# A sort inside a graph kernel: other digits, paired comparisons, attributes split once, loads divided at partition 112

### Which function is being tuned?

```python
def L0(x, rbf, ei):                       # row = src, col = dst
    filt = silu(rbf @ Wf1 + bf1) @ Wf2 + bf2          # from the 20 attributes
    agg = segment_sum(x[col] * filt, row, num_segments=50000)
    h = silu(agg @ Wu1 + bu1) @ Wu2 + bu2
    return x + gamma * (h - mean(h)) * rsqrt(var(h) + 1e-5) + beta
def L1(x, src, dst):
    e = relu((x[dst] - x[src]) @ theta_w.T + theta_b + x[src] @ phi_w.T + phi_b)
    out = segment_max(e, dst, num_segments=50000)
    return where(isfinite(out), out, 0)
x = layernorm(x + L0(x, edge_attr_20, [src, dst]))
x = layernorm(x + L1(x, src, dst))
```

### What was edited?

The low digit now chooses the row of the table (two halves of 128 rows) and the high digit the column, so that the table is 2x196 wide and not 2x256. One comparison over four sub-tiles replaces four comparisons, with each digit written twice so that the last dimension is a pair. The rounding of the table to bf16 moves from VectorE to ScalarE. GpSimd no longer splits the attributes tile by tile; ScalarE and GpSimd do it for all tiles at once during the count. Loads of 127 partitions are divided into 112 and 15. The last-edge table is transposed on TensorE before it is stored.

```diff
 # loads (SyncE; the same for the ScalarE queue's key loads, next_dst and attributes)
+        CUT = FULL // 16 * 16                      # FULL = 127, CUT = 112
-            sp.dma_start(key_i[0:FULL, 0, :], src[0:FULL * COLS]...)
+            for lo, hi in ((0, CUT), (CUT, FULL)):
+                sp.dma_start(key_i[lo:hi, 0, :], src[lo * COLS:hi * COLS]...)
 # attributes (GpSimd): attr_parts(t), 6 instructions a tile, goes out of the second pass
+            for j in range(2):
+                for q in range(SPLITS):            # SPLITS = 7, CH = 28
+                    pool.wait_ge(sort_s[0]["attr_cast"], j * SPLITS + q + 1)
+                    pool.tensor_tensor(attr_s[:, q*CH:(q+1)*CH, :], attr_s[:, q*CH:(q+1)*CH, :],
+                                       attr_p[:, q*CH:(q+1)*CH, (0, 3)[j], :], ALU.subtract)
-            pipeline(pool, NT, 2, [(0, attr_parts), (3, scatter_payload(0, sort_s[0], sorted0))])
+            pipeline(pool, NT, 2, [(0, scatter_payload(0, sort_s[0], sorted0))])
 # TensorE
-                        mm = pe.matmul(tab_bank[0:min(P, HI - c * P), c * LO:(c + 1) * LO],
-                                       hot_hi[:, s, g, c * P:min((c + 1) * P, HI)], hot_lo[:, s, g, :], ...)
+                        mm = pe.matmul(tab_bank[:, c * HI:(c + 1) * HI], row_hot[:, s, g, c * P:(c + 1) * P],
+                                       col_hot[:, s, g, :], ...)
+                def last_rows_in(t):               # for the first tile only: 4 transposes of cnt_s
+                def base_in(t):                    # the same two matmuls as before, as a stage of lag 1
 # ScalarE
+            for j in range(3):
+                for q in range(SPLITS):
+                    wait(act, sort_s[0]["attr_left"], (j - 1) * SPLITS + q + 1 if j else 0)
+                    act.copy(attr_p[:, q*CH:(q+1)*CH, (0, 3, 5)[j]:(3, 5, 6)[j], :], attr_s[...] broadcast)
+                def table_high(t):
+                    act.wait_ge(so["added"], t.n)  # (base_in for the first tile)
+                    wait(act, so["looked_up"], 2 * (t.n - 1))
+                    act.copy(tab_hi[:, s, :], tab_bank[:, 0:2 * HI]).then_inc(so["tab_hi_ready"], 1)
-                    pipeline(act, NT, 2, [(2, lay_out), (1, silu_h1), (0, high_copy), (0, attr_copy)])
+                    pipeline(act, NT, 2, [(2, table_high), (2, lay_out), (1, silu_h1), (0, high_copy),
+                                          (0, attr_copy), (1, last_rows_out)])
 # VectorE
-                for g in range(SUB):
-                    dve.tensor_scalar(hot_hi[:, s, g, 0:HI], iota_b[:, 0:HI], parts[:, s, 0, g:g + 1], ...is_equal)
+                dve.tensor_tensor(row_hot[:, s, :, :].rearrange("p g (k b) -> p g k b", b=2),
+                                  numbers(LO), digits(s, 0, LO), ALU.is_equal)
-                for g in range(SUB):
-                    mm = dve.tensor_scalar(hot_lo[:, s, g, :], iota_b[:, :], parts[:, s, 1, g:g + 1], ...is_equal)
+                dve.tensor_tensor(col_hot[:, s, :, :].rearrange("p g (k b) -> p g k b", b=2),
+                                  numbers(HI), digits(s, 1, HI), ALU.is_equal)
                 def prepare(t):
-                    for e in range(SUB):
-                        mm = dve.scalar_tensor_tensor(out=earlier[:, s, e, e*P:(e+1)*P], ..., in1=before_b[:, :],
-                                                      op0=ALU.is_equal, op1=ALU.mult)
-                        if e < SUB - 1:
-                            mm = dve.tensor_scalar(earlier[:, s, e, (e+1)*P:TE], ..., ALU.is_equal)
+                    for e in range(SUB):
+                        mm = dve.tensor_scalar(earlier[:, s, SUB-1-e, e*P:TE], row_line[:, s, e*P:TE], ..., ALU.is_equal)
+                    # then one multiply of the four 128x128 squares by before_b
+                    dve.tensor_tensor(own, own, before_b[...] broadcast, ALU.mult)
                 def read_table(t):
-                    dve.tensor_scalar(tab_hi[:, s, :], tab_bank[:, :], ROUND, ROUND, ALU.add, ALU.subtract)
                     dve.wait_ge(so["tab_hi_ready"], t.n + 1)
-                    dve.tensor_tensor(tab_lo[:, s, :], tab_bank[:, :], tab_hi[:, s, :], ALU.subtract)
+                    dve.tensor_tensor(tab_lo[:, s, :], tab_bank[:, 0:2 * HI], tab_hi[:, s, :], ALU.subtract)
```

More of the change, by code:

```diff
@@ L96, in build @@
     HI = PAD_KEY // LO + 1
-    assert EP < SKIP - 1 and P < HI
+    assert EP < SKIP - 1 and HI % 4 == 0 and LO == 2 * P
     assert N <= PAD_KEY < LO * LO and KC == 2 and D == LO
@@ L185, in build @@
         msg = msg_hot[:, :].rearrange("p (c e) -> p c e", c=KC)
[L186 to L189, removed]
+        row_hot = msg_hot[:, :].bitcast(BF16).rearrange("p (s g k) -> p s g k", s=2, g=SUB)
+        col_hot = sb("col_hot", [P, 2, SUB, HI], BF16)
+        twice = sb("twice", [P, 2, 2, SUB, 2], BF16)
+        row_line = sb("row_line", [P, 2, TE], BF16)
+        row_hot_t = sb("row_hot_t", [P, 2, 2, TE], BF16)
         acc_earlier = sb("acc_earlier", [P, 2 * SUB * D])
@@ L193, in build @@
         earlier = acc_earlier[:, :].bitcast(BF16).rearrange("p (s g e) -> p s g e", s=2, g=SUB)
[L194 to L197, removed]
+        tab_hi = sb("tab_hi", [P, 2, 2 * HI], BF16)
+        tab_lo = sb("tab_lo", [P, 2, 2 * HI], BF16)
+        cnt_s = sb("cnt_s", [P, 2, HI])
+        incl = sb("incl", [P, 2, HI])
         tot = sb("tot", [P, 2])
         off = sb("off", [P, 2])
-        base = sb("base", [P, 2, LO])
+        base = sb("base", [P, 2, HI])
         place_f = sb("place_f", [P, 2, SUB])
         place_i = sb("place_i", [P, 2, SUB], I32)
-        picked = sb("picked", [P, SUB, LO], BF16)
+        picked = sb("picked", [P, SUB, HI], BF16)
         pay_t = sb("pay_t", [P, 2, SUB, W0])
@@ L331, in build @@
         REST = E - FULL * COLS
+        CUT = FULL // 16 * 16
+        SPLITS = 7
+        CH = COLS // SPLITS
+        assert CH * SPLITS == COLS
         def halves(a):
@@ L454, in _ @@
             pool.tensor_tensor(cols[:, 4, :], cols[:, 2, :], cols[:, 3, :], ALU.add).then_inc(s_w2, 1)
[L455 to L459, removed]
+            pool.wait_ge(s_const, 12)
+            pool.wait_ge(s_src_in, 48)
+            pool.wait_ge(s_key_in, 16 * 12)
             pool.tensor_copy(pay[:, 1, :, 1], other_i[:, 0, :])
@@ L464, in _ @@
             mm.then_inc(s_pay, 1)
[L465 to L476, removed]
-                    pool.nop(nofuse=True)
[L478 to L489, removed]
+            for j in range(2):
+                for q in range(SPLITS):
+                    pool.wait_ge(sort_s[0]["attr_cast"], j * SPLITS + q + 1)
+                    pool.nop(nofuse=True)
+                    pool.tensor_tensor(attr_s[:, q * CH:(q + 1) * CH, :], attr_s[:, q * CH:(q + 1) * CH, :],
+                                       attr_p[:, q * CH:(q + 1) * CH, (0, 3)[j], :],
+                                       ALU.subtract).then_inc(sort_s[0]["attr_left"], 1)
             def scatter_payload(a, so, table):
@@ L595, in add_counts @@
                     for c in range(2):
-                        mm = pe.matmul(tab_bank[0:min(P, HI - c * P), c * LO:(c + 1) * LO], hot_hi[:, s, g, c * P:min((c + 1) * P, HI)],
-                                       hot_lo[:, s, g, :], start=False, stop=(g == SUB - 1 and c == 1),
+                        mm = pe.matmul(tab_bank[:, c * HI:(c + 1) * HI], row_hot[:, s, g, c * P:(c + 1) * P],
+                                       col_hot[:, s, g, :], start=False, stop=(g == SUB - 1 and c == 1),
                                        skip_group_check=True)
@@ L614, in place_edges @@
                           skip_group_check=True).then_inc(so["offset"], 1)
[L615 to L618, removed]
+                def base_in(t):
+                    if t.k is None and t.c == 0:
+                        pe.wait_ge(so["prefix"], 6)
+                        pe.matmul(tab_bank[:, 0:HI], ident[:, :], base[:, 0, :], start=True, stop=False,
+                                  skip_group_check=True)
+                        pe.matmul(tab_bank[:, HI:2 * HI], ident[:, :], base[:, 1, :], start=False, stop=False,
+                                  skip_group_check=True).then_inc(so["base_in"], 1)
                 def high_rows(t):
@@ L632, in attr_rows @@
                     for g in range(SUB):
-                        mm = pe.transpose(attr_bank[:, g * P:(g + 1) * P], attr_c[:, t.slot(2), g, :], ident_b[:, :])
+                        mm = pe.transpose(attr_bank[0:G * len(PAIRS), g * P:(g + 1) * P],
+                                          attr_p[:, bass.ds(t.n * SUB + g, 1), :, :].rearrange("p a k g -> p (a k g)"),
+                                          ident_b[:, :])
                     mm.then_inc(so["attr_bank"], 1)
+                def last_rows_in(t):
+                    if t.k is None and t.c == 0:
+                        pe.wait_ge(s_vector, 3)
+                        for j, rows in enumerate((P, HI - P)):
```

(139 more changed lines are left out.)

95 lines of the change are left out of this document (41 added, 54 removed).

### What does the profiler show before the change?

One profiled execution on the slowest core, in us unless ns is written; L12 is line 12 of the kernel. 1 busy time (PEld: TensorE's weight loads), 2 busy tenths in 40 slices (PEclk: granted clock), 3 DMA queues, 4 the chain that ended last, 5 costly groups with the idle time before them and its releaser, 6 DMA issues.

```text
span 2311.8 us, 35203 instructions
## 1 busy us (share of the span) xinstructions
PE 1891.4 (82%) x8206; PEld 1195.7 (52%) x8271; DVE 1671.4 (72%) x5642; ACT 1015.0 (44%) x2163; POOL 1477.6 (64%) x1703
## 2 busy tenths in 40 slices
PE   5599999995999999868787788837877788777874
PEld 3488888883666666523333333324544455544552
DVE  7899999995999999878888888825444444444443
ACT  0033333321444434447777777734443444444442
POOL 2167777775454444277777777737777777777773
PEclk9899999997999999989999999969888888888887
DMA  1011111125666666359999999942333333333331
GB/s 53 35 55 65 67 65 62 63 72 168 189 179 178 185 178 198 124 171 333 342 340 340 342 340 332 346 135 73 81 87 92 94 94 96 97 99 99 98 99 46
DMA packets 242132, 353.22 MB, mean 153 GB/s; under 512 B 109307, under 2 KB 167475, under 8 KB 241962
## 3 DMA queue, kind: packets, MB, share of 16 engines
q1 hardware_dynamic: 149842, 185.21, 25.0%
q0 software_dynamic: 65856, 141.45, 19.4%
q10 hardware_dynamic: 26392, 26.09, 3.3%
HBM read 210.72 MB, written 180.54 MB: 169 GB/s over the span
## 4 chain that ended last, share of the span: by engine, by line
PE 23%; POOL 21%; issue 18%; DMA 15%; DVE 12%; ACT 4%; another core or an unknown queue 4%; SPq 1%; POOLq 1%; DVEq 0%; ACTq 0%
POOL gathered_all L508 6%; DMA layer_all<-d_sorted,node_i 5%; PE bank L651 5%; DMA gathered_all<-in_x_dram,ends_i 4%; POOL layer_all L545 4%; POOL out_dram L517 4%; POOL node_x_all L508 3%; PE bank L816 3%; PE bank L818 3%; DVE layer_all L1214 3%; POOL sorted L500 2%; DMA out_dram<-node_x_all 2%; DMA node_x_all<-x_tab,ends_i 2%; PE bank L797 2%
## 5 line engine op out<-in xcount | busy, mean ns | idle before, releaser
L545 POOL DMA_INDIRECT layer_all<-d_sorted,node_i x392 | 391.2, 998 | 125.7 <-issue 107.0
L508 POOL DMA_INDIRECT gathered_all<-in_x_dram,ends_i x196 | 201.2, 1026 | 222.4 <-DVE ends_i L1150 170.7
L779 PE MATMUL bank<-layer_all,ident 128*128 128x512 f32 x392 | 201.3, 638 | 97.8 <-DVE layer_all L1290 97.7
L1375 DVE TENSOR_TENSOR_SCAN layer_all<-same_row,layer_all,bank 128x512 f32<-128x512 f32 x96 | 122.9, 1280 | 211.5 <-PE bank L818 211.5
L500 POOL DMA_INDIRECT sorted<-pay_t,place_i x196 | 195.3, 997 | 84.8 <-issue 72.7
L945 ACT ACTIVATE node_x_all<-bank,neg,inv 128x256 f32<-128x256 f32 x392 | 224.5, 573 | 56.4 <-DVE neg L1321 56.4
L517 POOL DMA_INDIRECT out_dram<-layer_all,tail_i x196 | 195.6, 998 | 79.5 <-issue 56.7
L508 POOL DMA_INDIRECT gathered_all<-x_tab,ends_i x196 | 188.4, 961 | 90.2 <-issue 60.7
L947 ACT ACTIVATE layer_all<-bank,neg,inv 128x256 f32<-128x256 f32 x392 | 225.7, 576 | 0.0
L508 POOL DMA_INDIRECT node_x_all<-x_tab,ends_i x196 | 185.2, 945 | 59.7 <-issue 57.9
L816 PE MATMUL bank<-h_xt,w_dst 128*128 128x512 f32 x392 | 217.0, 637 | 0.0
(11 more groups left out here) (186 smaller groups left out, 3934.3 us busy)
## 6 DMA issues: line engine op xcount, KB each, us to landing
node_x_all<-in_x_dram SPq DMA_DIRECT2D x97, 512.0 KB
x_tab<-layer_all SPq DMA_DIRECT2D x97, 512.0 KB, 3.8
out_dram<-node_x_all SPq DMA_DIRECT2D x97, 512.0 KB, 5.0
edge<-sorted SPq DMA_DIRECT2D x49, 520.0 KB, 4.3
d_sorted<-layer_all ACTq DMA_DIRECT2D x49, 512.0 KB, 3.2
layer_all<-d_sorted,node_i POOLq DMA_INDIRECT x392
sorted<-pay_t,place_i POOLq DMA_INDIRECT x196, 2.5
gathered_all<-in_x_dram,ends_i POOLq DMA_INDIRECT x196
```

The source lines that it names most:

```text
L508: pool.indirect_dma_start(out=to[:, g, :], out_offset=None, in_=table, in_offset=bass.IndirectOffsetOnAxis(ap=idx[g], axis=0)).then_inc(do ...
L545: pool.indirect_dma_start(out=node_d[0:rows, s, j, :], out_offset=None, in_=d_sorted, in_offset=bass.IndirectOffsetOnAxis(ap=node_i[0:rows ...
L779: pe.matmul(z[i], ident[0:rows, 0:rows], node_d[0:rows, s, 2 * i:2 * i + 2, :].rearrange("p a d -> p (a d)"), start=False, stop=True).then ...
```

### What were the times without the change?

| | |
|---|---|
| median of 3 runs | 2308.59 us (2308.18 to 2311.73) |
| the profiled execution: its own time, its span | 2313.53 us, 2311.8 us |
| busy over the span: PE, DVE, ACT, POOL | 82%, 72%, 44%, 64% |
| 50 to 100 us (count): PE, DVE, ACT, POOL busy | 32.29, 48.41, 0.00, 0.00 of 50 us; DMA 28 GB/s |
| 200 to 250 us (second pass): PE, DVE, ACT, POOL busy | 49.68, 49.30, 16.23, 36.08 of 50 us; TensorE's granted clock 1.00 |
| 600 to 800 us (layer 0): PE, DVE busy | 195.57, 184.88 of 200 us |

### What did the forecast say?

VectorE was taken to bound the count, and a ring of waits through VectorE, TensorE and ScalarE the second pass. Savings of 32 us ahead of that pass and 12 us in it sum to 44 us: 2265 us, between 2234 and 2284.

### Faster or slower?

Change in run time: -1.2%.

The changed kernel takes 2282.49 us (median of 4 runs, 2280.64 to 2283.28); the kernel before took 2309.37 us beside it (2308.18 to 2311.73). The ratio is 0.988, with a 95% interval of 0.9868 to 0.9892: 26.9 us less. The two profiled executions lie 31.3 us apart (2313.53 us of time and 2311.8 us of span before, 2282.21 us and 2280.5 us after). The one of before was 4 us above its median, so the traces show some 4 us more than the medians.

A forecast was written before the change was run, and what follows sets the result against it.

The forecast's parts named there:

- about 32 us come ahead of the second pass: Sort, before its second pass: divided loads (about 8 us), first keys some 5 us earlier and whole-tile comparisons (19 us) save about 32 us.
- the term of the comparisons: Count in the sort, bound by VectorE: whole-tile comparisons take about 1.2 us a tile instead of 1.58, saving 19 us over 49 tiles.
- the first keys come 5 us earlier: Start of the sort: divided loads bring the first keys some 5 us earlier.
- the end of ScalarE's wait gives 8 us: Ahead of the second pass: divided loads end GpSimd's 81.1 us key-load wait, ScalarE's stuck queue and VectorE's 7.2 us wait; about 8 us.
- a new ring, not TensorE, sets the pace of the second pass: Second pass: VectorE's tile, TensorE's attribute transposes, ScalarE's attribute copy and rounding wait on each other in turn, about 7.85 us a tile.
- this ring gives 0.25 us a tile, 12 us in all: Second pass: the pace falls from 8.1 us a tile to the ring's 7.85, saving 0.25 us over each of 49 tiles, 12 us.
- TensorE itself needs 7.2 us a tile: Second pass: 34 matmuls lose 60 of 256 columns, 0.87 us a tile less, leaving TensorE 7.2 us of the 8.1.
- a looser ring: Second pass: if the ring of waits binds less than read, TensorE's 7.2 us a tile give up to 30 us more.
- the paired comparisons might run at one element a cycle: Opposite case: count about 2.1 us a tile, ring about 9.1 us, kernel near 2370 us; slower was given a chance of 0.05.

### Why was the prediction right in direction and too high in size?

The main cause of the gain of 26.9 us (2309.37 to 2282.49 us, ratio 0.988) is an earlier start of the second pass of the sort, by 20.6 us in the traces. The larger part of that is the division of the 127-partition loads: put alone into the kernel before, it brought that start forward by 11.0 us and the time down by 11.5 us (2312.95 to 2301.46 us). What kept the gain small are two losses: in the count GpSimd's subtractions hold up VectorE, and in the second pass a ring of waits takes up nearly all that TensorE and VectorE no longer have to do.

The forecast was 2265 us, between 2234 and 2284 us. The measured time lies 1.5 us inside the slow end. No term of the forecast stood for the loss in the count, which is worth 16.8 us by span, and part of the gain in the second pass came from a place that the forecast had not looked at; that the time stayed inside is in part luck.

- **That about 32 us come ahead of the second pass: the direction held, the size did not (20.6 us).** The step that failed is the term of the comparisons. They were to save 0.38 us x 49 = 19 us. Whole-tile comparisons do run at 1.16 us a tile instead of 1.58 us, as forecast, but the count became only 4.5 us shorter (96.81 - 14.48 = 82.3 us against 88.65 - 10.83 = 77.8 us). The prediction did not ask what the attribute split does to VectorE once it moves under the count: for 23.1 us GpSimd runs 14 subtractions of 1.69 us, and in that time a tile of comparisons takes 3.32 us. Without these subtractions the count took 61.4 us, the second pass began 16.4 us earlier and the kernel took 2265.21 us. The Trainium skill ("SBUF — State Buffer", section "Who interferes with whom") says that a VectorE instruction with two SBUF inputs contends with a GpSimd instruction that reads SBUF, and that whichever issues first has the shared ports for its whole instruction while the other is blocked. By that rule the trace agrees for the 1024-element comparison, which has two inputs: it takes 1.76 us instead of 0.69 us beside the subtractions, and 1.77 us once more at 23.08 us, beside an addition of GpSimd (22.95 to 24.30 us). It does not settle the rest: the 784-element comparison has two inputs as well and keeps 0.55 us, and the cast, with one input, grows from 0.17 to 1.24 us.
- **That the first keys come 5 us earlier: 3.65 us.** They were there 8.1 us earlier (4.76 instead of 12.90 us), but VectorE's first instruction on them then took 4.45 us, against 0.27 us before, and ended only when GpSimd's memsets did.
- **That the end of ScalarE's wait gives 8 us: 12.4 us.** From the finished count to the first table subtraction it is now 8.4 us and was 20.8 us. The division alone gives 8.9 us of it; the rest comes with the narrower table and the later computation of the shift, which were not run by themselves.
- **That a new ring, not TensorE, sets the pace of the second pass: the mechanism is right, its size was put too low.** The ring goes from VectorE's last addition through TensorE's attribute transposes, ScalarE's copy and ScalarE's rounding to VectorE's first subtraction of the next tile. It was put at 7.85 us a tile and takes 8.12 us: VectorE's part was put at 6.1 us and is 6.19 us, the way round at 1.75 us and is 1.97 us. The four transposes take 0.66 us in the ring, and 0.39 us in the kernel with the ring opened. With the rounding moved ahead of ScalarE's copies, and nothing else, the pace is 7.26 us and the kernel takes 2244.39 us.
- **That this ring gives 0.25 us a tile, 12 us in all: it gives next to nothing a tile, and the 8.7 us that the pass gained (393.3 to 384.6 us) are mostly something else.** From the third to the 30th distance between table subtractions the kernel before took 8.15 us a tile on average and the changed kernel 8.12 us. Of the 8.7 us 1.5 come in the first two distances and 6.3 in the last 18, where the kernel before slowed to 8.31 us a tile and the changed kernel did not. That the pass as a whole gained 8.7 us, not far from 12, is therefore luck.
- **That TensorE itself needs 7.2 us a tile: 7.26 us** when the ring is opened and TensorE is 100% busy. The 30 us that a looser ring might have given came out at 37.1 us by span, as the ring was slower than forecast.
- **That the paired comparisons might run at one element a cycle, which was put at 2.1 us a tile: they do not.** A tile takes 1.16 us; 1024 elements a partition take 0.69 us in one instruction, where four comparisons of 256 took 0.87 us.
- **Sum.** 44 us were forecast and 26.9 us measured (31.3 us between the two traces). Against the traces 12.7 us are missing: the count fell short by 14.5 us, the second pass by 3.3 us and the keys by 1.35 us; the end of ScalarE's wait brought 4.4 us more than forecast, and 2 us come from behind the second pass, where none were forecast.

What stays open: why in the kernel before the last 18 distances of the second pass were longer than those in front of them. The kernel with the division alone shows the same (8.12 us from the third to the 30th, then 8.35 us), so the division does not end it; which other part of the change does was not tried.

### What carries over to other kernels?

Where two engines are both near 100% and the change relieves both, look for what they wait on next: follow each in-order engine's list once round, and put an operation that was moved to another engine ahead of the copies there that hang on the end of the tile. Moving it in ScalarE's list was worth 37 us here, more than the whole change. Work put "under" another stage on GpSimd is free only if VectorE's instructions there do not slow; compare the same instruction's duration inside and outside of the overlap, since such a loss shows up as busy time. And before a gain a tile is multiplied by all tiles, see whether the pace before is the same from the first tile to the last.

### What did the runs show of the hardware that was not expected?

A load of 127 partitions is slow and holds up all behind it. Before, the DMA traffic stood near 27 GB/s from about 20 to 105 us, until 2.4 MB of keys and attributes were in, and the issue of the last small key load stayed 66.87 us in ScalarE's queue. Divided into 112 and 15 partitions, the key and attribute loads of the changed kernel were all issued by 8.7 us. The Trainium skill ("DMA: Bandwidth & Descriptors", section "Why a DMA increments its semaphore by 16 and not by 1") states that the number of engines is the largest one up to 16 that divides the slowest dimension of both sides, and that 127 partitions go to one engine; 112 would go to 16. By that rule the traces agree: before, a share of 0.06 of the 16 DMA engines was busy from 28 to 52 us, about one engine of 16, at 26 GB/s; in the changed kernel the traffic ran at 230 GB/s from 10 to 20 us.

GpSimd's memsets seem to hold VectorE too. In the changed kernel VectorE's first instruction on the keys, 196 int32 values a partition, started at 4.76 us and ended at 9.21 us; another of the same size took 0.44 us right behind it. In the kernel before, VectorE's first instruction on the keys, of the same size, started at 12.90 us, after the last memset, and took 0.27 us. GpSimd's timeline of the changed kernel beside it:

```profile
3.78 3.35 POOL L440 MEMSET node_x_all<- 128x3920 f32 x1
7.08 0.30 POOL L441 MEMSET wf_s<- 128x256 bf16 x1
7.33 0.41 POOL L442 MEMSET last_edge<- 128x392 f32 x1
7.70 1.39 POOL L443 MEMSET pay<- 128x1568 f32 x1
```

The last memset ends at 9.09 us. Three kernels show the long duration: the changed one, the one with the subtractions taken away (4.42 us) and the one before with the division alone (4.52 us), where this is the very instruction that took 0.27 us. That the memsets are the cause is read from this coincidence; it was not tried.

TensorE's granted clock also fell in the slow stretch. From 28 to 52 us it averaged 0.57 in the changed kernel, nearer to the 1.2 GHz level than to 2.4 GHz, with TensorE busy for 10.70 of 24 us; with the subtractions taken away it stayed at 1.00, with 17.29 us busy. It seems to cost nothing there, as VectorE, busy for all 24.00 us, sets the pace.
